# WKV in a four-stage kernel: a normaliser that does not depend on the keys, and sums, turning and division moved between engines

**Profiler page.** How to read it: one execution, slowest core, us unless ns; L and a number is a source line. 1 busy time by engine, 2 the same in 40 slices (tenths; PEclk the granted TensorE clock), 3 DMA queues, 4 the chain that set the end, 5 groups by cost and what they waited for, 6 DMA issues and landing times.

```text
span 382.4 us, 5757 instructions
## 1 busy us (share of the span) xinstructions
PE 238.0 (62%) x1812; PEld 154.9 (40%) x1812; DVE 253.7 (66%) x535; ACT 136.1 (36%) x257; POOL 185.3 (48%) x206
## 2 busy tenths in 40 slices
PE   0303020587897899926777669786321999999810
PEld 0303010343745899823433224344220566666500
DVE  2899998996462632579965796664464677777406
ACT  0433022101123232533474445462310476767500
POOL 6587658813418322336599340325342156666620
PEclk9955555598989999985888989897655899999865
DMA  6999999100004014067002003011012413321036
GB/s 177 304 361 393 305 381 381 55 0 30 28 0 144 17 41 179 27 200 262 0 3 83 2 0 86 17 44 56 16 71 73 122 50 101 94 67 38 34 97 234
DMA packets 36589, 43.69 MB, mean 114 GB/s; under 512 B 7371, under 2 KB 28406, under 8 KB 36560
## 3 DMA queue, kind: packets, MB, share of 16 engines
q1 hardware_dynamic: 30864, 37.18, 29.7%
q0 software_dynamic: 2640, 6.12, 4.4%
q10 hardware_dynamic: 3056, 0.02, 0.4%
HBM read 25.44 MB, written 18.94 MB: 116 GB/s over the span
## 4 chain that ended last, share of the span: by engine, by line
PE 47%; DVE 31%; issue 8%; DMA 7%; POOL 3%; ACT 2%; SPq 1%; DVEq 0%; POOLq 0%; ACTq 0%
PE ps L1298 34%; DVE arena L1126 4%; DVE arena L978 4%; PE ps L1490 3%; DVE xn L926 3%; PE ps L1494 3%; DVE st L916 2%; DVE arena L949 2%; DVE arena L946 2%; PE ps L1682 1%; POOL rs L462 1%; DVE arena L963 1%; PE ps L1655 1%; DMA arena<-made 1%; DMA x_sb<-in_x 1%
## 5 line engine op out<-in xcount | busy, mean ns | idle before, releaser
L1298 PE MATMUL ps<-wts,arena 128*128 (+1 forms) x324 | 66.8, 344 | 0.6 <-ACT arena L730 0.6
L663 ACT ACTIVATE arena<-ps 128x256 f16<-128x256 f32 (+2 forms) x62 | 31.3, 512 | 45.9 <-PE ps L1655 19.0
L1298 PEld LDWEIGHTS ps<-wts,arena 128*128 128x128 f16 (+1 forms) x324 | 36.3, 114 | 18.0 <-issue 1.1
L1126 DVE TENSOR_REDUCE arena<-ps 128x4 f32<-128x1024 f32 (+1 forms) x24 | 28.8, 1217 | 13.8 <-PE ps L1494 13.7
L635 POOL DMA_INDIRECT made<-arena x23 | 22.8, 991 | 23.3 <-ACT arena L879 22.3
L461 POOL TENSOR_SCALAR rs<-mv 128x2 f32<-128x2 f32 (+1 forms) x12 | 4.1, 340 | 53.2 <-DVE mv L919 53.0
L788 ACT ACTIVATE arena<-ps 128x1024 f32<-128x1024 f32 x24 | 24.3, 1022 | 11.6 <-PE ps L1494 11.2
L1298 PE MATMUL ps<-xT,sw_sb 128*128 128x512 f32 x48 | 27.8, 735 | 0.8 <-ACT xT L663 0.7
L926 DVE TENSOR_SCALAR xn<-x_sb,mv,rs 128x256 f32<-128x256 f32 x32 | 21.0, 706 | 6.3 <-POOL rs L462 6.2
L1298 PE MATMUL ps<-arena,wts 128*128 128x128 f32 x192 | 22.8, 276 | 1.1 <-DVE x_sb L989 1.1
L630 POOL TENSOR_TENSOR arena<-arena 128x256 f16<-128x256 f32 x23 | 15.8, 686 | 15.8 <-ACT arena L868 15.4
(11 more groups left out here) (214 smaller groups left out, 618.3 us busy)
## 6 DMA issues: line engine op xcount, KB each, us to landing
disp<-zrow SPq DMA_DIRECT2D x9, 1040.0 KB, 14.2
wts<-in_L_ffn_W SPq DMA_DIRECT2D x16, 352.0 KB, 7.8
wts<-in_L_ffn_gate_up_proj SPq DMA_DIRECT2D x8, 512.0 KB, 4.9
arena<-disp SPq DMA_DIRECT2D x23, 130.0 KB, 2.1
wts<-in_L_ffn_W SPq DMA_DIRECT2D x8, 256.0 KB, 7.6
wts<-in_L_ffn_down_proj SPq DMA_DIRECT2D x8, 256.0 KB, 5.7
arena<-made SPq DMA_DIRECT2D x8, 256.0 KB, 4.6
xn<-disp SPq DMA_DIRECT2D x4, 260.0 KB, 3.6
```

Of the source, the lines that this page charges most:

```text
L663: a.activation(dst, src, ACT.Copy).then_inc(done, 1)
L1126: v.reduce_max(mmax[:, b % 2, qt, h0:h0 + nh].rearrange("p (h a) -> p a h", a=2), sub_cols(ps[:, bank:bank + 2, :], nh), AXX).then_inc(nat ...
L1298: return t_.matmul(o, lhsT=l, rhs=r, start=start, stop=stop)
```

**Old kernel.**

| what | value |
|---|---|
| time, median of 3 (lowest to highest) | 383.56 us (378.57 to 383.76) |
| the profiled execution's time, and its span | 384.11 us, 382.4 us |
| busy TensorE (matmul), VectorE, ScalarE, GpSimd | 238.0, 253.7, 136.1, 185.3 us |
| first WKV scan on VectorE starts (L946) | 16.40 us |
| 22 to 36 us: VectorE, GpSimd, TensorE busy | 13.89, 11.28, 3.65 of 14.00 us |
| 36 to 60 us: VectorE, GpSimd, TensorE busy | 23.69, 16.41, 1.97 of 24.00 us |
| granted TensorE clock 0 to 22, 22 to 75, 75 to 92 us | 0.95, 0.50, 0.82 of full speed |

**Task.**

```python
def _wkv(w, u, k, v):
    Bn, Tn, Cn = k.shape
    NEG_INF = jnp.float32(-1e+38)

    def step(carry, kv_t):
        p, q, o = carry
        kt, vt = kv_t
        no = jnp.maximum(o, u + kt)
        A = jnp.exp(o - no)
        E = jnp.exp(u + kt - no)
        y = (A * p + E * vt) / (A * q + E)
        no2 = jnp.maximum(w + o, kt)
        A2 = jnp.exp(w + o - no2)
        E2 = jnp.exp(kt - no2)
        return ((A2 * p + E2 * vt, A2 * q + E2, no2), y)
    init = (jnp.zeros((Bn, Cn), k.dtype), jnp.zeros((Bn, Cn), k.dtype), jnp.full((Bn, Cn), NEG_INF, k.dtype))
    kT = jnp.moveaxis(k, 1, 0)
    vT = jnp.moveaxis(v, 1, 0)
    _, yT = jax.lax.scan(step, init, (kT, vT))
    return jnp.moveaxis(yT, 0, 1)

x = x + jnp.tanh(g_xattn[0]) * _L0_xattn_ref(4, 256, 256, L0_xattn_w, L0_xattn_u, _layernorm(x, axis=-1), ctx_2048)
x = x + jnp.tanh(g_ffn[0]) * _L0_ffn_ref(_layernorm(x, axis=-1), L0_ffn_Wg, L0_ffn_W1, L0_ffn_W3, L0_ffn_W2, L0_ffn_sw1, L0_ffn_sw3, L0_ffn_sw2)
x = x + jnp.tanh(g_xattn[1]) * _L1_xattn_ref(_layernorm(x, axis=-1), ctx_2048, ctx_2048)
x = x + jnp.tanh(g_ffn[1]) * _L1_ffn_ref(_layernorm(x, axis=-1), L1_ffn_router_weight, L1_ffn_router_bias, L1_ffn_gate_up_proj, L1_ffn_gate_up_proj_bias, L1_ffn_down_proj, L1_ffn_down_proj_bias)
```

**Modification.** The running maximum is replaced by tables of w, u and the position alone: o(t) = max(t max(w, 0), u), built on VectorE by `tables`. TensorE adds a table to the turned keys in PSUM (a matmul of the identity with the table, then four matmuls of key tiles with the identity), and ScalarE takes the exponential from PSUM. VectorE multiplies by the values and scans numerator and denominator. TensorE adds the scanned sums and the current token's terms while it turns them back to token rows. ScalarE forms the reciprocal as exp(-ln), and VectorE refines it with a Newton step, divides and adds the residual. GpSimd has no WKV work left; pad memsets of the weights move from GpSimd to VectorE, with one semaphore for them instead of two counts. The gates' tanh is taken first on ScalarE, and two table loads are written by hand. On VectorE and TensorE the order of the work around it changes: both residual adds come before the router of the first half. The reciprocals use spare room (`R`, `Z`) in `bias3`.

```diff
-        w0 = seqs(KC)
-        kT = seqs(NG)
+        HS = seqs(NG)
+        HV = seqs(NG)
+        AT = seqs(KC)
         vT = take(NG * 512).rearrange("p (n a t) -> p n a t", n=NG, a=2)
-        O, A2, E2, EV, NO, AA, EE, T1 = [seqs(2) for _ in range(8)]
-        PP, QQ, T2 = EV, E2, NO
+        BS = take(NG * 512).rearrange("p (n a t) -> p n a t", n=NG, a=2)
+        BV = take(NG * 512).rearrange("p (n a t) -> p n a t", n=NG, a=2)
+        o_tab = take(KC * SEQ).rearrange("p (h t) -> p h t", h=KC)
+        g_tab = take(KC * S).rearrange("p (h t) -> p h t", h=KC)
+        b_tab = take(KC * S).rearrange("p (h t) -> p h t", h=KC)
+        iota_s = take(S)
+        w_pos = take(KC)
+        spare3 = bias3[:, :].bitcast(FP32)
+        R = spare3[:, 0:1024].rearrange("p (g i d) -> p g i d", g=2, i=2)
+        Z = spare3[:, 1024:2048].rearrange("p (g i d) -> p g i d", g=2, i=2)
 
...
             g = nc.gpsimd
+            g.iota(iota_s[:, :], pattern=[[1, S]], base=0, channel_multiplier=0, allow_small_or_imprecise_dtypes=True)
+            g.memset(AT[:, :, :, 0:1], 0.0)
+            g.memset(HS[:, :, :, 0:1], 0.0)
+            g.memset(HV[:, :, :, 0:1], 0.0).then_inc(scan_pads_ok, 1)
...
-            def exponents(n):
...
-                g.tensor_tensor(cur(E2, b), cur(kT, n), cur(O, b), ALU.subtract).then_inc(e2_ok, 1)
...
-                g.tensor_tensor(cur(AA, b), prev(O, b), cur(NO, b), ALU.subtract).then_inc(aa_ok, 1)
...
-            def weighted_values(n):
...
-                g.tensor_tensor(cur(EV, b), cur(E2, b), vT[:, n], ALU.mult).then_inc(ev_ok, 1)
...
-                g.tensor_tensor(cur(T2, b), cur(EE, b), vT[:, n], ALU.mult).then_inc(t2_ok, 1)
...
-            def denominator(n):
...
-                link(g.tensor_tensor(cur(O, b), cur(AA, b), prev(QQ, b), ALU.mult))
-                g.tensor_tensor(cur(O, b), cur(O, b), cur(EE, b), ALU.add).then_inc(den_ok, 1)
...
-                g.tensor_tensor(cur(T1, b), cur(T1, b), cur(T2, b), ALU.add).then_inc(num_ok, 1)
...
-            exponents(0)
-            weighted_values(0)
-            exponents(1)
-            weighted_values(1)
-            denominator(0)
-            denominator(1)
-            exponents(2)
-            weighted_values(2)
-            exponents(3)
-            weighted_values(3)
             rstd(2, 1, 0, 4)
-            denominator(2)
-            denominator(3)
+            rstd(3, 1, 4, 4)
 
...
-            def kv(n):
-                if n == 0:
-                    act.wait_ge(pads_ok, 1)
-                evac(cur(kT, n), ps[:, n % 2, :].rearrange("p (a t) -> p a t", a=2), kT_ps, n + 1, kT_ok)
-                evac(vT[:, n], ps[:, 2 + n % 2, :].rearrange("p (a t) -> p a t", a=2), vT_ps, n + 1, vT_ok)
+            def v_evac(n):
+                evac(vT[:, n], ps[:, 4 + n, :].rearrange("p (a t) -> p a t", a=2), vT_ps, n + 1, vT_ok)
 
             def exps(n):
-                for buf, ready, done in ((A2, a2_ok, a2_exp), (E2, e2_ok, e2_exp), (EE, ee_ok, ee_exp), (AA, aa_ok, aa_exp)):
-                    act.wait_ge(ready, n + 1)
-                    a.activation(cur(buf, n % 2), cur(buf, n % 2), ACT.Exp).then_inc(done, 1)
-
-            kv(0)
-            kv(1)
+                banks = [ps[:, 2 * (n % 2) + c, :].rearrange("p (a t) -> p a t", a=2) for c in range(2)]
+                act.wait_ge(hb_ps, 2 * n + 1)
+                a.activation(HS[:, n, :, 1:SEQ], banks[0], ACT.Exp).then_inc(h_ok, 1)
+                act.wait_ge(hb_ps, 2 * n + 2)
+                a.activation(BS[:, n], banks[1], ACT.Exp).then_inc(b_ok, 1)
+
+            def ratio(p, g):
+
+                n = 2 * p + g
+                act.wait_ge(nd_ps, n + 1)
+                a.activation(R[:, g], ps[:, 4 + 2 * g:6 + 2 * g, 0:D], ACT.Ln).then_inc(r_ok, 1)
+                act.wait_ge(r_ok, 2 * n + 1)
+                a.activation(R[:, g], R[:, g], ACT.Exp, scale=-1.0).then_inc(r_ok, 1)
+
+            act.wait_ge(gates_in, 32)
+            a.activation(tg[:, :], gates[:, :], ACT.Tanh).then_inc(tg_ok, 1)
+            a.preload_act_table_set("natural_log_exp_and_others")
+            act.wait_ge(tables_ok, KC)
+            act.wait_ge(scan_pads_ok, 1)
+            for h in range(KC):
+                a.activation(AT[:, h, :, 1:SEQ], BV[:, 0, h, :].unsqueeze(1).to_broadcast([P, 2, S]), ACT.Exp).then_inc(at_ok, 1)
+            v_evac(0)
             exps(0)
+            v_evac(1)
             exps(1)
-            kv(2)
-            kv(3)
-            act.wait_ge(small_in, 16 * SMALL)
-            a.activation(tg[:, :], gates[:, :], ACT.Tanh).then_inc(tg_ok, 1)
+            v_evac(2)
             exps(2)
+            v_evac(3)
             exps(3)
+            for p in range(NP2):
+                for g in range(2):
+                    ratio(p, g)
+            a.preload_act_table(ACT.Tanh)
 
...
+            v.memset(sw1_sb[:, :, H:HP], 0.0)
+            v.memset(sw3_sb[:, :, H:HP], 0.0)
+            v.memset(w1_sb[:, :, :, H:HP], 0.0)
+            v.memset(w3_sb[:, :, :, H:HP], 0.0)
+            v.memset(sw2_sb[HR:P, HC - 1, :], 0.0)
+            v.memset(w2_sb[HR:P, :, HC - 1, :], 0.0).then_inc(pads_ok, 1)
+
+            def tables(h):
+
+                u, o = u_sb[:, h:h + 1], o_tab[:, h, :]
+                chain(v.tensor_scalar(o[:, 1:SEQ], iota_s[:, :], w_pos[:, h:h + 1], u, ALU.mult, ALU.max))
+                link(v.tensor_copy(o[:, 0:1], u))
+                chain(v.tensor_scalar(g_tab[:, h, :], o[:, 1:SEQ], -1.0, None, ALU.mult))
+                chain(v.tensor_scalar(b_tab[:, h, :], o[:, 0:S], -1.0, u, ALU.mult, ALU.add))
+                v.scalar_tensor_tensor(BV[:, 0, h, :], o[:, 0:S], w_sb[:, h:h + 1], o[:, 1:SEQ], ALU.add, ALU.subtract).then_inc(tables_ok, 1)
+
+            def tile(n):
+
+                h = n % KC
+                if n == 0:
+                    dve.wait_ge(at_ok, KC)
+                dve.wait_ge(h_ok, n + 1)
+                dve.wait_ge(vT_ok, n + 1)
+                chain(v.tensor_tensor(HV[:, n, :, 1:SEQ], HS[:, n, :, 1:SEQ], vT[:, n], ALU.mult))
+                multiplied = step[0]
+                dve.wait_ge(b_ok, n + 1)
+                chain(v.tensor_tensor(BV[:, n], BS[:, n], vT[:, n], ALU.mult))
+                dve.wait_ge(v_chain, multiplied)
+                chain(v.tensor_tensor_scan(flat(HS, n), flat(AT, h), flat(HS, n), 0.0, ALU.mult, ALU.add))
+                v.tensor_tensor_scan(flat(HV, n), flat(AT, h), flat(HV, n), 0.0, ALU.mult, ALU.add).then_inc(scan_ok, 1)
+
+            def divide(p, g):
+
+                banks = ps[:, 4 + 2 * g:6 + 2 * g, :]
+                dve.wait_ge(r_ok, 2 * (2 * p + g) + 2)
+                dve.wait_ge(tg_ok, 1)
+                chain(v.tensor_tensor(Z[:, g], banks[:, :, D:2 * D], R[:, g], ALU.mult))
+                link(v.scalar_tensor_tensor(R[:, g], banks[:, :, 0:D], -1.0, R[:, g], ALU.mult, ALU.mult))
+                link(v.scalar_tensor_tensor(Z[:, g], R[:, g], 2.0, Z[:, g], ALU.add, ALU.mult))
+                xs = x_sb[:, 4 * p + 2 * g:4 * p + 2 * g + 2, :]
+                last = v.scalar_tensor_tensor(xs, Z[:, g], tg[:, 0:1], xs, ALU.mult, ALU.add)
+                if g == 0:
+                    chain(last)
+                else:
+                    last.then_inc(x1_ok, 1)
+
             first_stats(0)
             dve.wait_ge(wu_in, 32)
-            dve.wait_ge(pads_ok, 1)
-            for h in range(KC):
-                chain(v.tensor_copy(w0[:, h, :, 1:SEQ], w_sb[:, h:h + 1].unsqueeze(2).to_broadcast([P, 2, S])))
+            dve.wait_ge(scan_pads_ok, 1)
+            link(v.tensor_scalar(w_pos[:, :], w_sb[:, :], 0.0, None, ALU.max))
+            tables(0)
             normal(0, 0, 0, 4)
+            tables(1)
             first_stats(1)
-
-            def head(n):
-
-                p, h = divmod(n, KC)
-                b = n % 2
-                dve.wait_ge(kT_ok, n + 1)
-                v.tensor_tensor_scan(flat(O, b), flat(w0, h), flat(kT, n), NEG, ALU.add, ALU.max).then_inc(o_ok, 1)
-                dve.wait_ge(o_ok, n + 1)
-                v.scalar_tensor_tensor(cur(A2, b), prev(O, b), w_sb[:, h:h + 1], cur(O, b), ALU.add, ALU.subtract).then_inc(a2_ok, 1)
-                v.scalar_tensor_tensor(cur(NO, b), cur(kT, n), u_sb[:, h:h + 1], prev(O, b), ALU.add, ALU.max).then_inc(no_ok, 1)
-                dve.wait_ge(no_ok, n + 1)
-                if n >= 2:
-                    dve.wait_ge(t2_ok, n - 1)
-                    dve.wait_ge(den_ok, n - 1)
-                v.scalar_tensor_tensor(cur(EE, b), cur(kT, n), u_sb[:, h:h + 1], cur(NO, b), ALU.add, ALU.subtract).then_inc(ee_ok, 1)
-
-            def scans(n):
-
-                b = n % 2
-                dve.wait_ge(a2_exp, n + 1)
-                dve.wait_ge(e2_exp, n + 1)
-                dve.wait_ge(ev_ok, n + 1)
-                v.tensor_tensor_scan(flat(QQ, b), flat(A2, b), flat(E2, b), 0.0, ALU.mult, ALU.add).then_inc(q_ok, 1)
```

(186 more changed lines are left out.)

**Outcome.** The kernel now needs 7.4% less time.

| | before | after |
|---|---|---|
| median of 4 runs (lowest to highest) | 383.07 us (378.57 to 383.76) | 355.38 us (351.0 to 365.64) |
| ratio to before, 95% interval | | 0.9262, 0.914 to 0.9383 |
| profiled execution, span | 384.11, 382.4 us | 355.65, 353.9 us |
| busy TensorE (matmul), VectorE, ScalarE, GpSimd | 238.0, 253.7, 136.1, 185.3 us | 258.2, 215.4, 137.4, 137.2 us |
| router of the first half starts | 85.22 us | 57.32 us |

The run at 365.64 us came at a lower granted clock than the other three and is left out of the ratio. The kernel got 27.7 us faster by the medians. The experts start 27.65 us earlier, and what follows them takes as long as before: the whole gain lies ahead of the router.

What follows compares the result with a forecast made beforehand. VectorE, fed by GpSimd, was taken to bound the stretch to the second residual add; shortening WKV moves residual adds to 58 us, experts from about 127 to 103: 383.6 - 24 = 359.6. Predicted 360 us, range 351 to 370.

Steps and rivals of the forecast that it cites:

- The slowing of neighbours: GpSimd's seven passes go, and with them, as a guess, their slowing of neighbours: scans 1.13 us on chain, 1.71 on average.
- The reciprocals: In WKV, VectorE loses its four transposed reciprocals, 13.4 us in all.
- The start of the tiles: WKV tiles were taken to start at about 20 us.
- TensorE's added work: Per WKV tile, table and key matmuls of about 5 us and sixteen sums of about 7 us.
- What is given back: First half's router and shared FFN follow the second residual; second turn comes at about 76 us, experts at about 103.
- The 58 us: Both residual adds behind WKV done near 58 us instead of 96.
- Downstream unchanged: Work downstream keeps its length, so the total is 383.6 - 24 = 359.6 us.
- The named way to no gain: TensorE runs added fp32 work at low clock, downstream clock drops too: about 388 us; chances same 0.05, slower 0.03.

**Why the prediction was right, and which steps of it missed.**

The forecast was 360 us, between 351 and 370 us; the kernel took 355.38 us against 383.07 us. The direction held, and so did the mechanism: WKV got shorter on VectorE, and what follows it moved ahead. That the number came so near is in part luck: both residual adds behind WKV were done 6.5 us earlier than forecast, and the way from there to the experts took 3 us longer, and inside these stretches, too, steps missed both ways.

**Main cause.** Before, VectorE set the end of WKV (the first stage), and GpSimd's seven passes for each WKV tile slowed it. With those passes cut to one column per sequence in the kernel before, and VectorE's WKV instructions left alone, the time fell to a ratio of 0.9533, about 18 us. With VectorE's four transposed reciprocals cut as well it fell to 0.9328, about 26 us, and the whole change reached 0.9262, 27.7 us by the medians. The router started 18.7 us earlier with the first cut, 26.6 us with both and 27.9 us with the change; with the reciprocals cut alone it was 7.3 us. Twelve GpSimd passes added to the new kernel, which nothing needs, gave back 9 to 10 us. So about two thirds of the outcome is GpSimd's load on VectorE, and most of the rest the reciprocals.

**The slowing of neighbours** was in the forecast as a guess, from scans of 1.13 us on the chain and 1.71 us on average. It was given no size of its own and entered only in that the new passes were priced at the shorter durations; 1.13 us was the scan's piece on the chain, while a whole one took 1.20 us at the least. It was the largest term: with GpSimd's passes cut in the kernel before, VectorE's durations fell by 18.7 us. Beside the twelve added passes, eight of nine VectorE instructions with two inputs in SBUF (the memory on which the engines work) took 1.0 to 1.07 us more, about one GpSimd pass. The Trainium skill, page "SBUF — State Buffer", section "SBUF: two separate sides", says that VectorE and GpSimd share one pair of ports as an exclusive lock, held for a whole instruction, which a VectorE instruction needs that has two SBUF inputs or runs in a two-port mode; by that rule the one that comes second waits until the other's instruction is done. The trace agrees, with 2.29 against 1.22 us for a scan and 1.75 against 0.68 us for a product beside the added passes, and no change for the reciprocal with its one input (3.34 us beside GpSimd's passes in the kernel before, 3.35 us with them cut).

**The reciprocals** came first among the passes that VectorE was to lose, with 13.4 us. Cut alone in the kernel before, they brought the router 7.3 us forward (time ratio 0.9856, interval 0.9746 to 0.9967): GpSimd's passes now slowed other instructions (4.3 us), and in the second half TensorE came last. Put back into the new kernel, they moved the second residual add by 6.5 us and the experts' start by 8.0 us.

**The start of the tiles** was put at 20 us, without a working, and was 16.43 us, as early as the first scan before (16.40 us). One part of this: the tables were new on VectorE, but the first four normalising passes took 1.38 us in place of 3.77 us. Over both halves a normalising pass took 0.41 us, against 0.78 us on average before.

**TensorE's added work** was put at 5 us per tile for tables and keys and 7 us per tile for the sums. Measured: 3.5 us for tables and keys; the 64 rows of two tiles' sums took 7.31 us in the first half, 3.7 us per tile, and 9.23 us in the second, in a stretch (37 to 47 us) whose granted clock was 0.80. Two errors partly cancelled here. A row was taken for a matmul, where an fp32 matmul of this program is two rows; and the mean of one row before, in part at a low granted clock (0.50 from 22 to 75 us), was taken as its cost, where rows overlap and the engine, busy from 7.59 us on, was granted a clock of 1.00 up to 32 us. Row count times the time between rows would have given it.

**What is given back** was foreseen in kind and put too small. The second residual add ends at 51.5 us in place of 96.25 us, 44.7 us earlier, but the experts start only 27.65 us earlier. The first half's turn, shared FFN and logits ran under VectorE's WKV before; now they are done only after it (46.3 to 57.3 us). One of the loads of ScalarE's function table that the change writes by hand stands in this stretch of the chain, with 1.28 us. And the first half's down projection (6.99 us) moves behind the second half's turn. The forecast had 58, 76 and 103 us for the residual, the second turn and the experts; they came at 51.5, 66.8 and 99.5 us. So the way from the residual to the experts was put at 45 us and took 48.0 us, against 30.9 us before. The second turn to the experts, put at 27 us as before (26.1 us), took 32.7 us, with the down projection now in it. The 58 us do not come out of the forecast's own terms either: put end to end (20, 26, 7, 7 and 1.3 us) they make 61 us.

**Downstream unchanged** held: 255.2 and 254.4 us from the experts' start to the end of the span.

**The named way to no gain**, TensorE at the low clock, did not come about: TensorE was granted a clock of 1.00 up to 32 us and of 0.73 to 0.84 from there to 58 us. The clock is not the cause of the gain either: filling TensorE's waits before raised it from 0.50 to 0.95 over 53 us and left the time at a ratio of 0.999. Where TensorE comes last it did show: eight rows of the shared FFN took 6.01 us in the new kernel with the reciprocal put back, where the granted clock was 0.62 from 58 to 67 us, and 3.68 us without it, at 1.00. Whether it makes up the last 2.9 us between the kernel with both cuts and the change was not tested.

**What to carry to other kernels.**

When VectorE bounds a stage, compare the least and the mean duration of each of its groups: where two-input passes vary by about the length of a GpSimd pass, GpSimd's passes may be paid for on VectorE, and taking work off GpSimd can be worth much even though GpSimd hardly stands on the chain of waits. Added idle passes test it. Price a cut by what fills the place it leaves: here about a third of the reciprocals' time (4.3 of 13.4 us) went to GpSimd passes that had run beside them. Price TensorE's work by the spacing of rows on the chain and by the count of rows, not by the mean of one.

**What the runs showed of the hardware.**

- GpSimd passes of 128x512 fp32 added 1.0 to 1.07 us to a VectorE product or scan that met them. A scan lost as much as a product that is half as long (2.29 against 1.22 us, 1.75 against 0.68 us), which fits a wait for one pass and not a lower rate. The twelve added passes were slowed too: they took 20.80 us, 1.73 us each, against 1.09 us for the shortest in the kernel before.
- Normalising passes with one tensor input are held up as well: four of 128x256 took 5.33 us beside the twelve added passes and 1.38 us without.
- A reciprocal of 128x512 fp32 on VectorE took 3.34 to 3.37 us, from SBUF or PSUM, with GpSimd busy or not; a product of that shape took 0.69 us.
